# A fused two-layer ConvNet / mixture kernel: loop written out, logarithm for the deviations, top-8 search in three stages, kept rows gathered once

## What was changed

The hardware loop goes: all 38 iterations are written out on every engine. The deviation is now Ln and then Exp with scale -0.5 on ScalarE, from one function table that is loaded at the start, and the reciprocal on VectorE is dropped; the Newton step stays. The top-8 search has three parts, of pairs 0 to 13, 14 to 23 and 24 to 31: the first is searched for maxima and positions in iterations 20 to 27 (one image in each), the second with the eight kept values of the first in iterations 30 to 33 (two images in each), the last at the end over 520 columns. Positions are turned into token numbers in iterations 28 and 34 and at the end, and the sums of exponentials are made per part and rescaled. SyncE stores, beside the output, each finished row and its normalized form side by side into a DRAM buffer (four more transfers per iteration), so that the end gathers both at once and has no layer norm of its own. The second expert product has tokens instead of weights as the stationary operand, in four column groups of the array, and is turned back by eight transposes.

```diff
-EARLY_PAIRS = PAIRS - 5
-LOOP_FROM = DEPTH + 2
+
+PART_PAIRS = (0, 14, 24, PAIRS)
+EARLY_PARTS = len(PART_PAIRS) - 2
+PART_AT = [PART_PAIRS[n] * J + K8 * n for n in range(3)]
+PART_END = [PART_PAIRS[n + 1] * J + K8 * n for n in range(3)]
+PART_BATCHES = ({20 + b: (b,) for b in range(B)}, {30 + n: (2 * n, 2 * n + 1) for n in range(B // 2)})
...
+        kept = nc.dram_tensor("kept_rows", (B, H, W, ROW), F32, kind="Internal").ap()
+        kept_pairs = kept.rearrange("b (q h) (j p) c -> q (h j) b p c", h=2, p=2)
+        kept_rows = kept.rearrange("b h w c -> (b h w) c")
...
-        def all_iterations(eng, iteration, loop_to=PAIRS):
-
-            for t in range(LOOP_FROM):
-                iteration(t, t % 2)
-            with eng.Fori(LOOP_FROM, loop_to, 2) as t:
-                iteration(t, 0)
-                iteration(t + 1, 1)
-            for t in range(loop_to, PAIRS + DEPTH):
+        def all_iterations(iteration):
+
+            for t in range(PAIRS + DEPTH):
                 iteration(t, t % 2)
...
+                    for p in range(2):
+                        sp.dma_start(kept_pairs[q][:, :, p, 0:C], x3_t[n][:, :, C * p:C * p + C]
+                                     ).then_inc(s_kept_x[n], 16)
                 q, n = t, par
                 if runs(q) and not (isinstance(q, int) and q == 0):
                     wait(sp, s_x1, 2 * (q - 1))
                     sp.dma_start(x_t[n][:, :, :], x_pairs[q]).then_inc(s_x_loaded[n], 16)
-
-            all_iterations(sp, iteration, PAIRS - 2)
+                q = t - L_LOGIT
+                if runs(q):
+                    sp.wait_ge(s_hat[3], q + 1)
+                    for p in range(2):
+                        sp.dma_start(kept_pairs[q][:, :, p, C:ROW], hat3[:, p::2, :]).then_inc(s_kept_hat, 16)
...
                 gp.wait_ge(s_stored[n], 16 * PAIRS // 2)
+                gp.wait_ge(s_kept_x[n], 16 * PAIRS)
+            gp.wait_ge(s_kept_hat, 32 * PAIRS)
             for s in range(SLOTS):
                 gp.wait_ge(s_sel, s // K8 + 1)
                 gp.indirect_dma_start(
-                    out=x_sel[:, s, :], out_offset=None, in_=out_rows,
-                    in_offset=bass.IndirectOffsetOnAxis(ap=sel_row[:, s:s + 1], axis=0)).then_inc(s_gathered, 16)
-
-            gp.wait_ge(s_sum[4], 1)
-            gp.tensor_scalar(ln_mean[4][:, :], ln_sum[4][:, :], 1.0 / C, 0.0, ALU.mult, ALU.add).then_inc(s_mean[4], 1)
-            gp.wait_ge(s_mean[4], 1)
-            gp.tensor_tensor(hat_sel[:, :, :], x_sel[:, :, :], spread_over(ln_mean[4][:, :], C), ALU.subtract
-                             ).then_inc(s_centred[4], 1)
-            gp.wait_ge(s_rstd[4], 1)
-            gp.tensor_tensor(hat_sel[:, :, :], hat_sel[:, :, :], spread_over(ln_rstd[4][:, :], C), ALU.mult
-                             ).then_inc(s_hat[4], 1)
+                    out=sel_rows[:, s, :], out_offset=None, in_=kept_rows,
+                    in_offset=bass.IndirectOffsetOnAxis(ap=sel_row[:, s:s + 1], axis=0)
+                    ).then_inc(s_gathered[s // K8], 16)
 
             for g in range(BG):
...
+            def log_then_power(l, count):
+
+                nc.scalar.activation(ln_dev[l][:, :], ln_var[l][:, :], ACT.Ln, bias=eps[(LN_EPS + (EPS_FFN,))[l]][:, 0:1]
+                                     ).then_inc(s_dev[l], 1)
+                act.wait_ge(s_dev[l], count + 1)
+                nc.scalar.activation(ln_guess[l][:, :], ln_dev[l][:, :], ACT.Exp, scale=-0.5).then_inc(s_guess[l], 1)
...
                 act.wait_ge(s_var[l], q + 1)
-                wait(act, s_newton[l], 3 * q)
-                nc.scalar.activation(ln_dev[l][:, :], ln_var[l][:, :], ACT.Sqrt, bias=eps[LN_EPS[l]][:, 0:1]
-                                     ).then_inc(s_dev[l], 1)
+                wait(act, s_rstd[l], q)
+                log_then_power(l, q)
...
+            def early_sums(t):
+
+                for n in range(EARLY_PARTS):
+                    for b in PART_BATCHES[n].get(t - 1, ()):
+                        act.wait_ge(s_early_ix, B * n + b + 1)
+                        act.wait_ge(s_early_neg, B * n + b + 1)
+                        part = logits[:, b, PART_AT[n]:PART_END[n]]
+                        nc.scalar.activation(part, part, ACT.Exp, bias=early_neg[:, n, b:b + 1],
+                                             accum_out=early_sum[:, n, b:b + 1]).then_inc(s_early_sum, 1)
+
...
+                early_sums(t)
                 deviation(0, t, par)
                 gate_evac(t, par)
                 y_evac(1, L_CONV1, t, par)
...
-                nc.scalar.activation(cmp[b % 2][:, :, :, :].rearrange("p g a c -> p (g a c)"), logits[:, b, 0:CHUNK], ACT.Exp,
-                                     bias=neg_max[:, b:b + 1],
-                                     accum_out=cand[:, b % B4, b // B4, 2 * K8:2 * K8 + 1]).then_inc(s_csum, 1)
+                if b >= 4:
+                    act.wait_ge(s_csum, b - 3)
+                nc.scalar.activation(z_half[b % 4][:, :], logits[:, b, PART_AT[2]:PART_END[2]], ACT.Exp,
+                                     bias=neg_max[:, b:b + 1], accum_out=late_sum[:, b:b + 1]).then_inc(s_csum, 1)
+            nc.scalar.activation(rescale[:, :, :], rescale[:, :, :], ACT.Exp).then_inc(s_rescale, 1)
...
+            nc.scalar.preload_act_table(ACT.Gelu)
...
-                    hidden_t[:, 2 * n:2 * n + 2, :, :, :].rearrange("p e a f b -> p (e a) f b"),
-                    banks[:, up_bank[n], :].rearrange("p (n f b) -> p n f b", f=4, b=E2)[:, :, :, 0:B], ACT.Copy
-                    ).then_inc(s_hid_t, 1)
+                    hidden_t[:, 2 * n:2 * n + 2, :, :, :].rearrange("p e a f b -> p (e a f b)"),
+                    banks[:, up_bank[n], :], ACT.Copy).then_inc(s_hid_t, 1)
+            act.wait_ge(s_down, 1)
+            nc.scalar.activation(down_sb[:, :], banks[:, 0, :], ACT.Copy).then_inc(s_down_sb, 1)
...
 
-                v, root, guess, trial = nc.vector, ln_dev[l], ln_guess[l], ln_trial[l]
-                dve.wait_ge(s_dev[l], count + 1)
+                v, guess, trial = nc.vector, ln_guess[l], ln_trial[l]
+                dve.wait_ge(s_guess[l], count + 1)
                 wait(dve, s_hat[l], count)
-                v.reciprocal(guess[:, :], root[:, :]).then_inc(s_newton[l], 1)
-                dve.wait_ge(s_newton[l], 3 * count + 1)
                 v.scalar_tensor_tensor(out=trial[:, :], in0=ln_var[l][:, :], scalar=(LN_EPS + (EPS_FFN,))[l],
                                        in1=guess[:, :], op0=ALU.add, op1=ALU.mult).then_inc(s_newton[l], 1)
-                dve.wait_ge(s_newton[l], 3 * count + 2)
+                dve.wait_ge(s_newton[l], 2 * count + 1)
                 v.scalar_tensor_tensor(out=trial[:, :], in0=trial[:, :], scalar=-0.5, in1=guess[:, :],
                                        op0=ALU.mult, op1=ALU.mult).then_inc(s_newton[l], 1)
-                dve.wait_ge(s_newton[l], 3 * count + 3)
+                dve.wait_ge(s_newton[l], 2 * count + 2)
                 v.scalar_tensor_tensor(out=ln_rstd[l][:, :], in0=trial[:, :], scalar=1.5, in1=guess[:, :],
                                        op0=ALU.add, op1=ALU.mult).then_inc(s_rstd[l], 1)
...
 
-                first = (t - (PAIRS + 2)) * 2 if isinstance(t, int) else B
-                if 0 <= first < B:
-                    dve.wait_ge(s_logit_sb, EARLY_PAIRS)
-                    for b in range(first, first + 2):
-                        nc.vector.max(out=logits[:, b, CHUNK:CHUNK + K8], in_=logits[:, b, 0:EARLY_PAIRS * J]
-                                      ).then_inc(s_early, 1)
+                for n in range(EARLY_PARTS):
+                    for b in PART_BATCHES[n].get(t, ()):
+                        dve.wait_ge(s_logit_sb, PART_PAIRS[n + 1])
+                        best = logits[:, b, PART_END[n]:PART_END[n] + K8]
+                        seen = logits[:, b, PART_AT[n] - (K8 if n else 0):PART_END[n]]
+                        nc.vector.max(out=best, in_=seen).then_inc(s_early, 1)
+                        dve.wait_ge(s_early, B * n + b + 1)
+                        nc.vector.tensor_scalar(early_neg[:, n, b:b + 1], best[:, 0:1], -1.0, None, ALU.mult
+                                                ).then_inc(s_early_neg, 1)
+                        nc.vector.max_index(out=early_pos[:, n, b, :], in_max=best, in_values=seen
+                                            ).then_inc(s_early_ix, 1)
+
+            def token_ids(done, n, pos, out, earlier):
+
+                v, after, low = nc.vector, cand_a, cand_b
+                one_hot = hat_tiles[:, 0, 0:HALF].rearrange("p (b k n) -> p b k n", b=B, k=K8)
+                if n:
+                    done(v.tensor_scalar(after[:, :, :], pos, float(K8), 0.0, ALU.subtract, ALU.max))
+                    pos_in = after[:, :, :]
+                else:
+                    pos_in = pos
+                done(v.tensor_scalar(low[:, :, :], pos_in, J - 1, 1, ALU.bitwise_and, ALU.logical_shift_left))
```

(143 more changed lines are left out.)

41 lines of the change are left out of this document (20 added, 21 removed).

## The program it belongs to

```python
def conv_ref(x, W):                       # a scan over the 64 rows
    def step(carry, row):
        new = row + relu(conv1d_same(carry, W))        # 9 taps
        return (new, new)
    ...
def L0_ffn(x):                            # 2 of 8 experts per token, softmax router
def L1_ffn(x):                            # 32 experts each choose 8 of an image's tokens
    logits = einsum('bsd,ed->bse', x, gate_w) + gate_b
    probs = softmax(logits, axis=1)       # over the tokens
    vals, idx = top_k(probs.transpose(0, 2, 1), 8)
    gathered = take_along_axis(x, flat_idx[:, :, None], axis=1)
    pooled = einsum('bked,bke->bed', gathered.reshape(...), topv)
    h = gelu(einsum('ebd,edh->ebh', concat(pooled, 1), weight1))
    out = einsum('ebh,eho->ebo', concat(h, 1), weight2)
    outputs = zeros.at[b, flat_idx].add(out * topv)
x = x + conv_ref(layernorm(x), L0_conv_W)
t = t + L0_ffn(layernorm(t), ...)
x = x + conv_ref(layernorm(x), L1_conv_W)
t = t + L1_ffn(layernorm(t), ...)
```

## Baseline

| what | value |
|---|---|
| time, median of 3 | 1517.2 us (1515.29 to 1521.49) |
| profiled execution's own time | 1517.52 us |
| its span | 1515.8 us, mean granted TensorE clock 0.945 |
| busy, share of the span | PE 85%, DVE 82%, POOL 46%, ACT 42% |
| chain that ended last, by engine | PE 47%, DVE 25%, issue 12%, ACT 10%, POOL 4% |
| start of the logits' copy (L562) of pairs 0, 2, 4 | 221.95, 301.38, 381.34 us |
| the same of pairs 29, 30, 31 | 1351.04, 1367.30, 1384.27 us |
| DMA packets | 75584, 40.04 MB; queue q1 9.1% of 16 engines |

### Its profile

The page is one execution under the profiler, slowest core; times in us unless marked ns, Lnnn a source line. Parts: engine busy times, 40 slices in busy tenths (PEclk is TensorE's granted clock), DMA queues, the critical chain, the costliest instruction groups (busy, mean ns, idle before and its releaser), DMA issues.

```text
span 1515.8 us, 21003 instructions
## 1 busy us (share of the span) xinstructions
PE 1295.9 (85%) x5762; PEld 607.0 (40%) x5826; DVE 1248.4 (82%) x2669; ACT 638.1 (42%) x1025; POOL 692.6 (46%) x676
## 2 busy tenths in 40 slices
PE   2687899999999999999999999999999998872154
PEld 1333344444444444444444444444444443330034
DVE  2578799888888998888898888998888887766954
ACT  1333354444454444455444444444444544224010
POOL 1334354455445555544554445544544554331334
PEclk9799999999999999999999999999999999995556
DMA  1000000000000000000000000000000000006000
GB/s 48 14 26 15 16 20 23 29 29 28 28 28 28 28 28 28 28 28 28 28 28 28 26 15 25 16 28 28 28 28 28 28 14 14 15 28 125 11 4 14
DMA packets 75584, 40.04 MB, mean 26 GB/s; under 512 B 5373, under 2 KB 75069, under 8 KB 75549
## 3 DMA queue, kind: packets, MB, share of 16 engines
q1 hardware_dynamic: 74269, 38.54, 9.1%
q0 software_dynamic: 1024, 1.04, 0.3%
q10 hardware_dynamic: 256, 0.03, 0.0%
HBM read 22.31 MB, written 17.30 MB: 26 GB/s over the span
## 4 chain that ended last, share of the span: by engine, by line
PE 47%; DVE 25%; issue 12%; ACT 10%; POOL 4%; DVEq 1%; SPq 1%; DMA 0%; another core or an unknown queue 0%; ACTq 0%; POOLq 0%
PE banks L1051 19%; PE banks L1025 10%; PE banks L1148 10%; DVE z_half L739 9%; ACT pair_tiles L527 8%; PE banks L1137 3%; DVE ln_trial L704 3%; PE banks L1177 2%; DVE pair_tiles L726 1%; DVE pair_tiles L744 1%; DVE ln_var L692 1%; DVE ln_sum L684 1%; DVE cand_pos L891 1%; DVE ln_guess L699 1%; POOL square L451 1%
## 5 line engine op out<-in xcount | busy, mean ns | idle before, releaser
L1051 PE MATMUL banks<-pair_tiles,conv_w 128*128 128x512 f32 x1260 | 618.9, 600 | 10.1 <-DVE pair_tiles L726 9.0
L739 DVE TENSOR_TENSOR z_half<-banks,pair_tiles 128x512 f32<-128x512 f32 x512 | 328.1, 682 | 58.7 <-PE banks L1137 50.9
L1051 PEld LDWEIGHTS banks<-pair_tiles,conv_w 128*128 128x128 f32 x1260 | 219.3, 193 | 181.5 <-issue 147.3
L1148 PE MATMUL banks<-z_half,expert_pair_w 128*64 128x512 f32 x1024 | 250.4, 607 | 6.7 <-DVE z_half L739 6.7
L398 POOL TENSOR_TENSOR hat<-hat,ln_rstd 128x1024 f32<-128x1024 f32 x64 | 121.7, 1901 | 202.9 <-DVE ln_rstd L707 202.9
L384 POOL TENSOR_TENSOR ln_mean<-ln_sum,one_over_c 128x16 f32<-128x16 f32 x128 | 28.3, 221 | 357.8 <-DVE ln_sum L684 357.8
L1137 PE MATMUL banks<-gate_c,spread 128*128 128x512 bf16 x480 | 154.2, 385 | 26.1 <-DVE z_half L739 21.3
L692 DVE TENSOR_REDUCE ln_var<-square 128x16 f32<-128x1024 f32 x128 | 154.8, 1209 | 9.8 <-ACT square L506 9.8
L527 ACT ACTIVATE pair_tiles<-banks 64x512 f32<-64x512 f32 x256 | 150.8, 589 | 21.0 <-PE banks L1025 15.4
L398 POOL TENSOR_TENSOR hat_tiles<-hat_tiles,ln_rstd 128x1024 f32<-128x1024 f32 x64 | 121.7, 1902 | 20.8 <-DVE ln_rstd L707 19.5
L506 ACT ACTIVATE square<-hat_tiles 128x1024 f32<-128x1024 f32 x64 | 67.7, 1058 | 146.9 <-POOL hat_tiles L390 146.9
(11 more groups left out here) (168 smaller groups left out, 1639.3 us busy)
## 6 DMA issues: line engine op xcount, KB each, us to landing
pair_tiles<-in_x SPq DMA_DIRECT2D x32, 512.0 KB, 4.1
out_x<-x_t SPq DMA_DIRECT2D x32, 512.0 KB, 3.2
pair_tiles<-in_L_ffn_weight SPq DMA_DIRECT2D x1, 2080.0 KB
conv_w<-in_L_conv_W SPq DMA_DIRECT2D x4, 80.0 KB, 2.5
bias_rest<-in_L_ffn_expert_b ACTq DMA_DIRECT2D x16, 2.0 KB
conv_w<-in_L_conv_W SPq DMA_DIRECT2D x4, 64.0 KB, 2.5
square<-out_x,sel_row POOLq DMA_INDIRECT x16, 2.4
out_x<-hat,dst_row POOLq DMA_INDIRECT x16, 2.2
```

Source lines behind the costliest of these rows:

```text
L739: nc.vector.tensor_tensor(z_half[(2 * k + p) % Z_BUFS][:, :], g_ps[p], halves(dup_c[n][p], k // EPAIRS), ALU.mult).then_inc(s_z, 1)
L1051: last = mm(conv_ps[l][:, :, lo:hi], conv_w[l][:, tap, :], src[:, :, lo + d:hi + d], start=(i == 0), stop=(i == len(SHIFTS) - 1))
L1148: mm(ffn_ps[hb][C * p:C * p + C, :], expert_pair_w[:, a, :], z_half[(2 * k + p) % Z_BUFS][:, :], start=False, stop=(a == EPAIRS - 1), skip ...
```

## On the chip

The edit saved 2.9% of the run time.

The changed kernel took 1474.49 us, the median of four runs (1473.69 to 1476.3), the kernel before 1518.56 beside it: a ratio of 0.9708, interval 0.9688 to 0.9727.

The account below looks back on a forecast made before the run. Repeated iterations were taken as bound by a chain through TensorE (busy 387 of 400 us) and VectorE (359), the end by one serial chain. Sum: -22 - 10 - 6 - 8 + 14 = -32, forecast 1485 us, range 1467 to 1502.

Parts of the forecast that it names:

- the logarithm: Repeated iterations: four reciprocals of 0.245 us go, one ScalarE wait grows by an Exp; 0.3 to 0.5 in some 20, -8.
- the searches: Iterations 20 to 33: 32 us of added VectorE work, 4 us free in 40, a little under half counted, +14 us.
- iterations 34 to 37: Each loses two maxima of 1.95 us; token numbers of part two take most of it back in 34: -10 us.
- The end: After pair 31, one serial chain: shorter searches, no layer norm of gathered rows, faster second expert product, less additions: -22 us.
- Writing out: Loop of repeated iterations: a pair of iterations takes 79.4 us written out, 80.0 in the loop; 12 turns give -6.
- The kept rows: Iterations' four extra stores of finished and normalized rows: they use idle queues, no time added.
- The other side: Whole kernel: searches fully paid, no gain from loop or logarithm, stores delay 32 iterations; about 1525 us; slower, chance 0.04.

## Afterwards

### Why the prediction was right in its direction and range, and what it sized wrongly

**The main cause, outright.** Of the 44 us, 21.2 come from the serial end, by its shorter searches, the gather without a layer norm, and the second expert product; this is read from the two traces, and no run undid a part of it. The other 22.6 come from the iterations, of which there is one for each pair of image rows; four layer norms, 0 to 3, run in each. There the cause is the logarithm: with square root and reciprocal put back, the changed kernel took 1507.4 instead of 1474.5 us, and its iterations without a search 39.68 instead of 39.05, as in the old kernel written out. What counts in it is the reciprocal that it took off VectorE, and this acts through the timing between VectorE and GpSimd more than through its length. One reciprocal of 0.25 us per iteration, put back as a spare ahead of the Newton step of layer norm 0, took the changed kernel from 1474.5 to 1500.1 us; four of them took it to 1515.6. In an iteration without a search one such reciprocal costs 0.55 us, 18 over all of them; the rest of the 25.6 us is that the searches of the best eight, which share VectorE, become dearer. With the reciprocal, a Newton operation of 0.17 us falls 0.02 us behind the start of a GpSimd operation of 1.90 us and lasts 1.91; without it, the last one starts 0.01 us ahead. And the same shortening brings GpSimd's scaling of layer norm 0 earlier, for which TensorE waits next. That the order of these two chains is the limit, and not the reciprocals' own time, is shown by the old kernel, written out, with all reciprocals and square roots kept: with both chains shortened by order alone it went from 1512.2 to 1482.6 us; with only VectorE's order changed, the long Newton operation was gone and it was still at 1515.8, as TensorE then waited 1.6 us per iteration for GpSimd's scaling instead of 0.4. So the missed collision alone does not give the gain. GpSimd's order alone was not tried, so whether those 30 us need both swaps or GpSimd's alone gives them stays open, and so does how the logarithm's gain divides between the two chains. Nor was the new order tried together with the logarithm.

**Why the sum came inside the range.** The forecast of -32 missed by 12, and its terms by more: the logarithm gave 13 more than forecast and the searches cost 5 less, while iterations 34 to 37 gave 7.5 less. That these misses partly cancel is luck.

**The end, forecast -22, measured -21.2: right in sum, with two sizes off.** From the last copy of the logits to the start of the ranking 29.22 us became 22.06, -7.2 where -8.5 was forecast. From there to the first expert product 45.5 became 37.3, -8.2 instead of -10.8: the first product of gathered rows with the probabilities took 3.10 us and the second, of the same shape, 0.61. Eight GpSimd products (3.57 us) started 0.1 us ahead of the first, which is the likely reason; no run moved them. The second expert product with its copy and transposes gave -6.2 instead of -2.5: the product took 3.69 us, not 6 to 7, copy and transposes 1.7 instead of 2.3. The stretch from the first to the second product took 0.5 us more.

**Iterations 34 to 37, forecast -10, measured -2.5: the step failed.** The forecast counted the eight maxima of 1.95 us, less the new token numbers, as if they were serial, and gave no reason. They ran beside convolutions on TensorE that had to be done anyway. When they went, TensorE's wait ahead of the next convolution fell only from 3.46 to 2.10 us in iteration 35 and from 2.65 to 2.43 in 36. A wait names the work that ended last, not by how much.

```profile
1343.03 4.38 PE L1051 MATMUL banks<-pair_tiles,conv_w 128*128 128x512 f32 x6 [3.46 <-DVE pair_tiles L726]
...
1360.68 2.80 PE L1051 MATMUL banks<-pair_tiles,conv_w 128*128 128x512 f32 x6 [2.65 <-DVE pair_tiles L726]
```
```profile
1320.93 2.80 PE L1142 MATMUL banks<-pair_tiles,conv_w 128*128 128x512 f32 x6 [2.10 <-DVE pair_tiles L763]
...
1336.79 4.50 PE L1142 MATMUL banks<-pair_tiles,conv_w 128*128 128x512 f32 x6 [2.43 <-DVE pair_tiles L763]
```

These are the convolutions after that wait in iterations 35 and 36, in TensorE's timeline, first of the kernel before and then of the changed one. The same six instructions take 2.80 us at a granted clock of 1.0 and 4.4 to 4.5 where it fell behind the wait for part of them (0.83 on average from 1341 to 1351 us before, 0.81 from 1336 to 1345 in the changed kernel): the fall came one iteration later, so it moves 1.6 us from one iteration to the next and changes no sum.

**Writing out, forecast -6, measured -4.8.** The kernel before, only written out, took 1512.2 us against 1516.9. Right. The forecast's 79.4 us for two written-out iterations is the distance of pairs 0 and 2, and the second of these iterations is in the loop; written out, two take 79.36.

**The logarithm, forecast -8: the term that was mis-sized.** The iterations up to pair 27 gave -20.1 us. The searches cost about 9 of them (0.30 us in each of eight iterations and 1.52 in each of two, against 39.05 without a search, and 0.95 and 2.50 in 32 and 33, against the written-out kernel), and writing out gave 8 in the traces, so the logarithm is worth about -20.1 - 9 + 8 = -21. An iteration without a search is 0.63 us shorter by it, and nearly all iterations share in that, where the forecast counted 0.3 to 0.5 in 20 of them. It took the four reciprocals of 0.245 us in part, by VectorE's busy time, and had no term for an operation that waits inside another engine's operation. The Newton step showed it before. These are its three operations of one shape in the kernel before, from 805 to 1205 us:

```profile
L704 DVE SCALAR_TENSOR_TENSOR ln_trial<-ln_trial,ln_guess 128x16 f32<-128x16 f32 x40 | 15.6, 391 | 1.4
L707 DVE SCALAR_TENSOR_TENSOR ln_rstd<-ln_trial,ln_guess 128x16 f32<-128x16 f32 x40 | 15.1, 377 | 1.4
...
L701 DVE SCALAR_TENSOR_TENSOR ln_trial<-ln_var,ln_guess 128x16 f32<-128x16 f32 x40 | 7.0, 175 | 1.4
```

The excess of the first two over 175 ns is 1.7 us per iteration, one collision in each.

The table loads on ScalarE, 1.28 us twice in each iteration before, were not what held the period: without any load the four spare reciprocals brought it to 39.94 us, and with all of them in place the two changes of order brought it to 38.77. What they cost by themselves no run shows. The Trainium skill, in "ScalarE: Activation LUTs", section "What ACT_TABLE_LOAD costs", gives about 1283 ns for such a load and some 1380 more for a drain. The trace before has 1283 too, but at the end a load began at 1449.72 us, 0.02 us behind the operation before it, and its square root followed at 1451.01, 1.29 us in all, so the measured 1.29 decides.

**The searches, forecast +14, measured about +9: right in kind, a little too dear.** VectorE had been freed, so it had room for them. With the square root back, the same searches cost 1.21 us in each of iterations 20 to 27 and 4.0 in 30 and 31. So this term hung on the one before it, and the forecast added the two as if they were apart. Their place matters too: put two steps earlier in VectorE's order the kernel took 1485.6 us.

**The kept rows, forecast free, were free.** Four more stores per iteration took the queue from 9.1% to 19.8% of the engines' span; with the square root back the period was 39.68 us, as in the written-out kernel without those stores.

**The other side.** The forecast named 1525 us, by fully paid searches, nothing from writing out and the logarithm, and stores that hold back x3 and hat3 by 1 us in each of 32 iterations. Its own terms give 1517 - 22 - 10 + 32 + 32 = 1549, so that sum is wrong. Neither came: VectorE was busy 169.1 of 200 us where it had been busy 179.8, which is 2.1 us more of room per iteration, and with the square root back the period was that of the kernel without the stores.

### What to carry to other kernels

Before a small VectorE operation is costed by its length, look at its group's mean against others of the same shape: a mean of twice the others' can mean that some of them stand behind a GpSimd operation, which the two timelines show, and 0.25 us of work ahead of it can decide this for 1.7 us. When two engines' chains are near each other in length, take the wait from one and read at once what the consumer waits for next; here one swap gave nothing and two gave 30 us. And the price of added work hangs on how full its engine is: the same search cost 0.30 us in the changed kernel and 1.2 with square root and reciprocal back. Work on the chain of waits with parallel work beside it is worth only the shortening of the consumer's wait.

### What the runs showed of the hardware that was not expected

- A scalar_tensor_tensor of 128x16 took 1.91 us when it started 0.02 us behind a GpSimd operation of 1.90 us, and 0.17 us otherwise; reductions of 128x1024 took 1.21 us with and without one beside them.
- With the searches put two steps earlier in VectorE's order, an operation (tensor_scalar) on 128x64 integers took 1.92 us in iteration 28, started 0.04 us behind a GpSimd operation of 1.90 us, and has a single SBUF tensor as input; the same line took 0.20 us at the end of the changed kernel, with no GpSimd operation beside it. The Trainium skill, in "SBUF — State Buffer", section "Who interferes with whom", counts tensor_scalar among those that can enter a mode that takes the shared ports; this row agrees, though no run here shows the mode itself.
- The second expert product, 128 instructions with 64-column weights and 8 moving columns, took 11.60 us, 91 ns each; with 32-column weights and 64 moving columns in four column groups the 128 took 3.69 us, 29 ns each, although the granted clock was 0.62 in the old stretch and 0.50 in the new.
